# Graph network: counts built per sub-window of 4 nodes, one-hots made once per edge tile, slots addressed by register

## The edit

A sub-window is now 4 destinations, 392 joint columns in one PSUM bank; two sub-windows are evicted together. Each tile's one-hots are made once, in a ring of 8 slots: 392 joint columns (source window by the destination's low two bits) and 640 key columns (source remainder for each of up to 5 consecutive sub-windows). TensorE picks slot and key columns by registers: each sub-window begins with a product of the tile that the last one ended with, and steps on through further tiles in a loop. A small product marks that an eviction may start. The dense products of a window run as one run of 98 at the end of the other window of its pair. One run on a zeroed ring is added at the start.

```diff
-SUB = 8
-SETS = 4
-STRIDE = 1024
-TURNS = P // SUB
+SUB = 4
+PER_EVICT = 2
+TURNS = P // (SUB * PER_EVICT)
+TURNS_A_CHUNK = TURNS // 2
+CHUNK = TURNS_A_CHUNK * PER_EVICT
...
-MAIN = 2
-EXTRA = 1
+KEYS = 5
+KEY_COLUMNS = KEYS * P
+TILE_ROW = JOINT + KEY_COLUMNS + P
+TILE_RING = 8
...
 # GpSimd
+            pool.wait_ge(sub_ready, 1)
+            nc.gpsimd.memset(tile_words, 0.0).then_inc(ring_cleared, 1)
+            nc.gpsimd.memset(count_bytes[:, 1, :], 0.0).then_inc(ring_cleared, 1)
...
 # ScalarE, eviction
-                act.wait_ge(main_used, i * (2 * TURNS) + (h * TURNS + t + 1 + SETS))
+                act.wait_ge(counted, i * (2 * TURNS) + (h * TURNS + t + 1))
...
 # VectorE
-                    dve.wait_ge(main_used, s4 * SETS + (a + 1))
-                    tile_hots(src_main[a], iota_main, src_rem[:, bass.ds(t0, MAIN)])
-                    for k in range(MAIN):
-                        made = joint_hot(joint_main[a][k], sub, t0 + k)
-                    made.then_inc(main_ready, 1)
...
+            def make_tile():
+
+                t = dve.snap(tile, min_val=0, max_val=TILES - 1)
+                row = (t & (TILE_RING - 1)) * TILE_ROW
+
+                dve.wait_ge(tile_done, t + 1)
+                nc.vector.tensor_scalar(tile_ring[:, bass.ds(row, JOINT)], iota_tile[:, 0:JOINT], joint_of[:, bass.ds(t, 1)],
+                                        None, ALU.is_equal)
+                nc.vector.tensor_scalar(tile_ring[:, bass.ds(row + JOINT, KEY_COLUMNS)], iota_tile, key_of[:, bass.ds(t, 1)],
+                                        None, ALU.is_equal).then_inc(tile_ready, 1)
+                dve.reg_add(tile, tile, 1)
+
+            def chunk_tiles(j):
+                n = dve.snap(steps_regs[j], min_val=0, max_val=TILES - 1)
+                with dve.If(n > 0):
+                    with dve.Fori(0, n):
+                        make_tile()
...
 # TensorE
+            def tile_product(to, at, key_at, first):
+                return nc.tensor.matmul(to, tile_ring[:, bass.ds(at + key_at, P)], tile_ring[:, bass.ds(at, JOINT)],
+                                        start=first, stop=True, skip_group_check=not first)
+
+            def sub_product(to, steps):
+
+                pe.reg_alu(key, key, P, ALU.add)
+                pe.reg_alu(key, key, JOINT + KEY_COLUMNS, ALU.min)
+                tile_product(to, pe.snap(row, min_val=0, max_val=(TILE_RING - 1) * TILE_ROW),
+                             pe.snap(key, min_val=JOINT, max_val=JOINT + KEY_COLUMNS), True)
+                n = pe.snap(steps, min_val=0, max_val=TILES - 1)
+                with pe.If(n > 0):
+                    with pe.Fori(0, n):
+                        pe.reg_add(tile, tile, 1)
+                        t = pe.snap(tile, min_val=1, max_val=TILES - 1)
+                        at = pe.snap((t & (TILE_RING - 1)) * TILE_ROW)
+                        pe.wait_ge(tile_ready, t + 1)
+                        tile_product(to, at, JOINT, False).then_inc(tile_done, 1)
+                        pe.reg_mov(row, at)
+                        pe.reg_mov(key, JOINT)
...
+            def mark(a):
+
+                nc.tensor.matmul(ps_mark[a], iota16[:, 0:P], iota16[:, 0:4], start=True, stop=True).then_inc(counted, 1)
...
+                        pe.load(steps_regs, sub_steps[0:1, bass.ds((i * SLOTS + j) * CHUNK, CHUNK)])
+                        for u in range(TURNS_A_CHUNK):
+                            turn = j % 2 * TURNS_A_CHUNK + u
+
+                            pe.wait_ge(sub_copied, i * (2 * TURNS) + (h * TURNS + turn + 1))
+                            for a in range(PER_EVICT):
+                                sub_product(ps_count[turn % 2][:, a, :], steps_regs[u * PER_EVICT + a])
+                            if turn < TURNS - 1:
+                                mark(turn % 2)
+                                continue
+
+                            pe.wait_ge(dense_taken, i * 2 + (h + 1))
+                            pe.sem_inc(pe_turn, 1)
+                            dense_run(1 - h)
                         with pe.If(i < at.rounds):
                             whole_block(at, i, j, ps_more_fused[j % 2])
```

More of the change, by code:

```diff
@@ L27 @@
 I32 = mybir.dt.int32
+I16 = mybir.dt.int16
 ALU = mybir.AluOpType
@@ L65 @@
 EPS = 1e-5
-assert BLOCKS % SLOTS == 0 and SUB * WINDOWS <= STRIDE and (P // SUB) % SETS == 0 and WINDOWS % GROUP == 0 and GROUPS % 2 == 0 and HEAD % 2 == 0 and P // SUB // SETS == 4
+assert BLOCKS % SLOTS == 0 and JOINT <= 512 and WINDOWS % GROUP == 0 and GROUPS % 2 == 0 and HEAD % 2 == 0
+assert RING_WORDS + TILES <= HEAD_NODES and TILE_RING & (TILE_RING - 1) == 0
 def PROJECT(p):
@@ L103, in gnn_program @@
         sumT = sbuf("sumT", [P, SUMS])
[L104 to L110, removed]
+        tile_words = sumT[:, 0:RING_WORDS]
+        tile_ring = tile_words.bitcast(F16)
+        joint_of = sumT[:, RING_WORDS:RING_WORDS + TILES]
+        key_of = sbuf("key_of", [P, TILES])
         wide = sbuf("wide", [P, WINDOWS * 3 * D // 2])
@@ L154, in gnn_program @@
         split_low = [s[:, BLOCK_TILES * 2 * D:].rearrange("p (k n) -> p k n", n=D) for s in split]
-        range_p = cut(msg_flat, 0, 2 * BLOCKS)
-        range_p1 = cut(msg_flat, 2 * BLOCKS, 2 * BLOCKS)
+        clamped = cut(msg_flat, 0, BLOCKS)
+        lowest = cut(msg_flat, BLOCKS, BLOCKS)
+        highest = cut(msg_flat, 2 * BLOCKS, BLOCKS)
+        unordered = cut(msg_flat, 3 * BLOCKS, 1)
         stage_fn = sbuf("stage_fn", [P, 2, GROUP * P])
         stage_flat = stage_fn[:, :, :].rearrange("p h n -> p (h n)")
[L160 to L166, removed]
+        iota_tile = cut(stage_flat, 0, KEY_COLUMNS // 2).bitcast(F16)
         dst_lo = sumT[:, 0:TILES].bitcast(I32)
         dst_hi = sumT[:, TILES:2 * TILES].bitcast(I32)
[L169 to L172, removed]
+        tile_most = sumT[:, HEAD_NODES:HEAD_NODES + TILES]
+        tile_least = sumT[:, HEAD_NODES + TILES:HEAD_NODES + 2 * TILES]
+        tile_minus = sumT[:, HEAD_NODES + 2 * TILES:HEAD_NODES + 3 * TILES]
+        tile_base = dst_lo
+        sub_count = sumT[0:1, HEAD_NODES:HEAD_NODES + SUBS]
+        sub_end = sumT[0:1, HEAD_NODES + SUBS:HEAD_NODES + 2 * SUBS]
+        sub_tmp = sumT[0:1, HEAD_NODES + 2 * SUBS:HEAD_NODES + 3 * SUBS]
+        sub_first = sumT[0:1, 0:SUBS].bitcast(I32)
+        sub_last = sumT[0:1, SUBS:2 * SUBS].bitcast(I32)
         tmp = sbuf("tmp", [P, GROUP, D])
@@ L222, in gnn_program @@
         ps_deg = ps[:, 0, 0:WINDOWS]
-        ps_sub = ps[0:1, 4:6, 0:P // SUB // 2 * HEAD]
-        ps_count = [ps[:, 4 + 2 * a:6 + 2 * a, 0:JOINT // 2] for a in range(2)]
+        ps_sub = ps[0:1, 4:8, 0:P // SUB // 4 * HEAD]
+        ps_count = [ps[:, 4 + 2 * a:6 + 2 * a, 0:JOINT] for a in range(2)]
+        ps_mark = [ps[:, 5 + 2 * a, 508:512] for a in range(2)]
         ps_more_fused = [ps[:, a, 2 * MORE:3 * MORE] for a in range(2)]
@@ L248, in gnn_program @@
         sub_ready = sem("sub_ready")
[L249 to L254, removed]
+        tile_ready = sem("tile_ready")
+        tile_done = sem("tile_done")
+        counted = sem("counted")
+        ring_cleared = sem("ring_cleared")
         sub_copied = sem("sub_copied")
@@ L861, in _ @@
             settle()
+            nc.vector.tensor_scalar(tile_minus, dst_rel[:, :], -1.0, None, ALU.mult).then_inc(block_range, 1)
             then(nc.vector.tensor_copy(dst_rem, row_i[:, :]))
-            then(nc.vector.scalar_tensor_tensor(joint_of, dst_hi, float(STRIDE), dst_lo, ALU.mult, ALU.add))
             then(nc.vector.tensor_single_scalar(dst_i, dst_i, 7, ALU.logical_shift_right))
@@ L874, in _ @@
             settle()
-            then(nc.vector.tensor_copy(src_rem[:, :], row_i[:, :]))
-            then(nc.vector.scalar_tensor_tensor(joint_of, dst_i, float(SUB), joint_of, ALU.mult, ALU.add))
+            then(nc.vector.scalar_tensor_tensor(key_of[:, :], dst_hi, float(P), row_i[:, :], ALU.mult, ALU.add))
+            then(nc.vector.scalar_tensor_tensor(joint_of, dst_i, float(SUB), dst_lo, ALU.mult, ALU.add))
             settle()
@@ L904, in _ @@
                                          ALU.subtract))
-            then(nc.vector.tensor_tensor(span_f[:, :], range_p1[0:1, BLOCKS:], clamped[0:1, :], ALU.subtract))
+            then(nc.vector.tensor_tensor(span_f[:, :], highest[0:1, :], clamped[0:1, :], ALU.subtract))
             settle()
@@ L934, in _ @@
             dve.wait_ge(sub_counted, 1)
-            then(nc.vector.tensor_copy(sub_count.rearrange("a (w b s) -> a b s w", b=2, s=P // SUB // 2),
+            then(nc.vector.tensor_copy(sub_count.rearrange("a (w b s) -> a b s w", b=4, s=P // SUB // 4),
                                        ps_sub.rearrange("a b (s w) -> a b s w", w=HEAD)))
@@ L976, in _ @@
             then(nc.vector.reciprocal(dinv[:, :], root[:, :]))
[L980 to L991, removed]
-                dve.wait_ge(extra_used[a], turn)
-                tile_hots(src_extra[a], iota_main[:, :, 0:EXTRA], src_rem[:, bass.ds(t, EXTRA)])
```

(143 more changed lines are left out.)

115 lines of the change are left out of this document (52 added, 63 removed).

## What the kernel has to compute

```python
def _gcn_conv(x, W, b, src, dst, norm):
    h = x @ W
    return segment_sum(h[src] * norm[:, None], dst, N) + b      # norm = dinv[src] * dinv[dst]

h = relu(layernorm(x))
x = x + gcn3(relu(gcn2(relu(gcn1(h)))))                         # with self loops
h = relu(layernorm(x))
hv, filt = h @ W_pre.T + b_pre, edge_attr_50 @ W_rad.T + b_rad
x = x + silu(segment_sum(hv[src] * filt, dst, N) @ W_post.T + b_post)
```

## Where the time went without the edit

| what | value |
|---|---|
| time, median of 3 | 5848.98 us (5843.95 to 5850.11) |
| profiled execution: span | 5845.3 us |
| TensorE products / VectorE / ScalarE / GpSimd busy | 4378.9 / 2819.8 / 946.0 / 2940.3 us |
| stage from 606 to 2128 us (build and first layer), busy: TensorE / VectorE / ScalarE | 1249.8 / 1123.1 / 697.8 us |
| source one-hots (L695, VectorE, 1188 operations) | 394.8 us |
| joint one-hots (L986, VectorE, 1988 operations) | 890.9 us |
| evictions of counts (L591, ScalarE, 800 operations) | 657.1 us, 822 ns each |
| dense products of the first layer (L1395, 4900) | 422.4 us |

### One profiled run, no edit

The page is one execution under the profiler, slowest core; times in us unless marked ns, Lnnn a source line. Parts: engine busy times, 40 slices in busy tenths (PEclk is TensorE's granted clock), DMA queues, the critical chain, the costliest instruction groups (busy, mean ns, idle before and its releaser), DMA issues.

```text
span 5845.3 us, 111101 instructions
## 1 busy us (share of the span) xinstructions
PE 4378.9 (75%) x31388; PEld 3515.8 (60%) x31389; DVE 2819.8 (48%) x8076; ACT 946.0 (16%) x2182; POOL 2940.3 (50%) x3031
## 2 busy tenths in 40 slices
PE   4657777888888888999689995566666666666665
PEld 3432344555555568999689995455555555555555
DVE  8978777777777764222342223422222222222225
ACT  0011233444455541000110000100000000000002
POOL 0021234455400004777547774177777777777772
PEclk9989999999999987999689996566566666666665
DMA  1000111122211113555135552022222222222221
GB/s 35 0 28 16 43 45 60 60 70 65 72 57 68 68 46 125 178 177 175 24 126 180 179 179 43 29 46 47 46 47 46 47 46 47 46 47 47 46 47 32
DMA packets 158668, 407.12 MB, mean 70 GB/s; under 512 B 67564, under 2 KB 80940, under 8 KB 139124
## 3 DMA queue, kind: packets, MB, share of 16 engines
q1 hardware_dynamic: 62068, 305.32, 14.8%
q0 software_dynamic: 96256, 98.76, 8.8%
HBM read 307.53 MB, written 96.33 MB: 69 GB/s over the span
## 4 chain that ended last, share of the span: by engine, by line
PE 36%; POOL 26%; issue 20%; DVE 11%; DVEq 5%; DMA 1%; SPq 0%; ACT 0%; POOLq 0%; ACTq 0%
POOL rows_flat L511 26%; PE ps L1281 14%; PE ps L1261 6%; PE ps L1382 5%; PE ps L1395 5%; PE ps L1253 5%; DVE sumT L986 4%; DVE hot L699 2%; DVE stage_fn L695 1%; PE ps L1239 1%; DVEq L1061 1%; DVEq L695 1%; DVE hot L1219 1%; DVEq L986 1%; DVE hot L689 0%
## 5 line engine op out<-in xcount | busy, mean ns | idle before, releaser
L511 POOL DMA_INDIRECT rows_flat<-table,row_stage x3008 | 2895.4, 963 | 1723.4 <-issue 1611.5
L1261 PE MATMUL ps<-hot,msg_flat 128*64 128x160 f32 x3136 | 810.1, 446 | 716.5 <-DVE msg_flat L807 716.5
L1261 PEld LDWEIGHTS ps<-hot,msg_flat 128*64 128x64 f32 x3136 | 651.7, 216 | 831.2 <-issue 731.0
L1382 PE MATMUL ps<-sumT,stage_fn 128*128 128x392 f16 x3976 | 859.8, 336 | 334.0 <-DVE sumT L986 193.3
L986 DVE TENSOR_SCALAR sumT<-stage_fn,sub_start,sumT 128x784 f16<-128x784 f16 x1988 | 890.9, 481 | 5.4 <-issue 4.4
L1382 PEld LDWEIGHTS ps<-sumT,stage_fn 128*128 128x128 f16 x3976 | 311.8, 98 | 861.1 <-issue 563.4
L1281 PE MATMUL ps<-wide,ring 128*128 128x192 bf16 x9800 | 826.4, 247 | 0.0
L591 ACT ACTIVATE ring<-ps 128x784 fp8e4<-128x784 f32 x800 | 657.1, 822 | 1004.9 <-PE ps L1382 976.9
L1281 PEld LDWEIGHTS ps<-wide,ring 128*128 128x128 fp8e4 x9800 | 803.8, 98 | 22.7 <-issue 22.7
L689 DVE TENSOR_SCALAR hot<-iota,dst_rel 128x160 f32<-128x160 f32 x3008 | 702.1, 304 | 227.2 <-issue 183.6
L807 DVE TENSOR_TENSOR msg_flat<-rows_flat,ps 128x512 f32<-128x512 f32 x196 | 134.7, 687 | 1009.1 <-DMA rows_flat<-table,row_stage 1008.7
(11 more groups left out here) (146 smaller groups left out, 2145.4 us busy)
## 6 DMA issues: line engine op xcount, KB each, us to landing
ring<-counts SPq DMA_DIRECT2D x100, 1568.0 KB
counts<-ring SPq DMA_DIRECT2D x50, 1568.0 KB, 6.3
rows_flat<-table,row_stage POOLq DMA_INDIRECT x3008
ring<-in_radial SPq DMA_DIRECT2D x196, 200.0 KB
table<-node SPq DMA_DIRECT2D x56, 224.0 KB, 1.9
out<-node SPq DMA_DIRECT2D x13, 224.0 KB
ring<-in_dst SPq DMA_DIRECT2D x1, 784.0 KB
ring<-in_src SPq DMA_DIRECT2D x1, 784.0 KB
```

The source lines that it names most:

```text
L511: nc.gpsimd.indirect_dma_start(out=rows[:, j, k * D:(k + 1) * D], out_offset=None, in_=table[:, :], in_offset=bass.IndirectOffsetOnAxis(ap ...
L1261: s = nc.tensor.matmul(to, of, mats[:, k, :], start=(k == 0), stop=(k == BLOCK_TILES - 1))
L1382: m = nc.tensor.matmul(to[:, c, :], sources[:, :, k], joint[k][:, c * (JOINT // 2):(c + 1) * (JOINT // 2)], start=first, stop=True, skip_g ...
```

## Measured

The kernel now needs 26.6% more time.

The kernel became slower: 7399.51 us (7393.34 to 7404.47, 4 runs) against 5846.47 us (5828.47 to 5850.11, 4 runs), a ratio of 1.266 with a 95% interval of 1.2635 to 1.2686. That is 1553 us more, where 5940 us had been forecast with a range up to 6120.

The account below looks back on a forecast made before the run. TensorE's sequencer was to bound the count stage, no engine being full: late windows 70 us, middle 30, early 50, less 70 hidden, plus dense run 8 and ring clearing 3, about 90 us more: 5940 us, between 5750 and 6120.

Parts of the forecast that it names:

- The place: The stage that builds the counts, about 606 to 2128 us, where no engine is full and the change was to act.
- What goes away: Count stage: joint one-hots from 1286 to about 730 us busy; count products from 3976 to 1600 + 1118, some 200 us.
- the price of a sub-window and of a step: TensorE's sequencer in the count stage: about 0.4 us for a sub-window without a step, about 0.45 more for a step.
- The load: TensorE's load of sixteen registers in the count stage, put at 1.15 us, 100 times.
- The sum for a late window: Sixteen turns of 1.2 us, 19 us, with dense products 8.3 and loads 1: about 28 against 24.6 us.
- 70 us were to be had behind dense products and blocks: Count stage: issue hidden behind dense products and blocks, together with the freed VectorE, was to give 70 us back.
- The other side: Count stage: sequencer runs ahead, turns near 1.0 us, VectorE's waits vanish; 110 us shorter, to 5740 us; faster had chance 0.34.

## Looking back

### Why the prediction was wrong, step by step

The main cause is TensorE's instruction sequencer. The change gave every count product an address made in registers, every sub-window of 4 destinations a branch, and every edge tile a loop step. Counted in the traces of the stage, register operations, moves, branches, loads and semaphore entries of that sequencer rose from 6471 to 16589, and their durations from 714 to 1674 us. Before the change the stage took 1688 us and after it 3237. With products reading a fixed place instead of an address from registers the stage fell to 2045 us: 968 us of that went between the count products, where the register work was; 95 went in the holes behind dense products, where the loop's jump back became short again; and 124 went because the clock recovered. With 32-bit instead of 16-bit steps as well it fell to 1786. So of the 1549 us that the stage grew, 968 go with the register work of the addresses, 248 to 258 with the width of the loaded steps, about 95 with the long jump, and about 124 with the lower clock, which is a consequence of the holes; 98 us remain.

- **The place was right.** The forecast had all effects in the stage that builds the counts, and named the sequencer as what would bound it. Outside that stage the two kernels differ by 2 us. The direction was forecast too, but for 90 us of the 1553: a sum so small has its sign by little more than luck.
- **What goes away came.** 2718 count products in place of 3976 and 1119 tiles' one-hots, as forecast. VectorE's were busy 805 us against 730 estimated and 1286 before. Hardly any of it was on the path: VectorE then waited 2144 us for TensorE, and the count products some 90 us for VectorE.
- **The step that failed is the price of a sub-window and of a step.** The forecast said 0.4 us for a sub-window without a step and 0.45 for a step. The trace has 0.72 and 0.78 (0.98 for a further step of the same loop). Two things were missing. Durations of entries were added up as if they touched: in this trace a 35 ns move is followed by the next entry 58 ns after its end, a 175 ns register operation and a 215 ns branch too (50 ns where the next is a weight load), so each entry costs its duration and some 58 ns. And there were more entries than assumed: six register entries and a branch a step. The difference, 0.32 us for 1600 sub-windows, 0.33 for 922 first steps and 0.53 for 196 further ones, is some 920 us. The small product that marks a turn as ready had no price at all; it costs 0.12 us, 750 times, 93 us.
- **The load was mis-sized by its type.** 1.15 us was forecast for sixteen registers and 3.79 measured, a hundred times, or 265 us. The rows it came from were loads of 32-bit elements; with 32-bit elements the same load took 1.107 us and the kernel 244 us less. The Trainium skill (Runtime: NRT & Kernel Launch, Instruction fetch mechanics) puts a register load at about 200 ns a register, bulk loads included; here, from a table in SBUF, the 16-bit load is near it with 237, the 32-bit one at 69 is not, and the measurement decides. The sum for a late window also took 1 us for its loads, where two at the forecast price make 2.3; and it wrote 1.2 us for two sub-windows and 0.7 steps, which are 1.1 at its own prices (the trace has 0.8 steps a turn).
- **Little was hidden.** 70 us were to be had behind dense products and blocks. In the trace the register load behind a dense run starts at 3007.5 us, 0.9 us before the run's last weight load, and a hole of 3.27 us follows the run. That is all the overlap that a run gives, some 45 us for 50 runs.
- **A jump was missing.** The outer loop's jump back took 4.7 us in 24 of 25 rounds, 113 us in all, where it took 0.21 before. It is on the path: behind a late dense run the next count product starts 3.4 us after the last weight load, and 8.2 to 8.7 us where the jump lies between. It goes with the length of the loop's body: with fixed addresses, with one loop for all steps of a chunk, and with both, the body is shorter and the 24 jumps took 0.21 us; with the 32-bit steps alone, or with added products, they took 4.6 to 5.1. And it is a fetch of instructions: two packets of 16 KB start on the instruction queue q8 inside each long jump, 220 in the last 22 rounds, and none in these rounds of any kernel whose jump is short. The Trainium skill (same page, same section) has a taken branch whose target is outside the fetched pages wait for its page to be fetched; the trace agrees. At what length the body stops fitting was not measured.
- **The low clock had no place in the forecast, and its part is small.** The granted clock of the stage fell from 0.98 to 0.60. With four added products behind each count product, which brought it to 0.90 and the count products to 337 ns, the stage was 3181 us instead of 3237, and sub-windows without a step stayed 0.73 us apart. So the low clock follows from the holes and is not the cause; it cost some 137 us inside the runs of dense products and blocks, of which the added products took 81 back elsewhere.
- **The other side.** Had the sequencer run ahead, the time would have been 5740 us. With addresses in registers it never does for long: its entries fill the time from one count product to the next.

A late window (30 to 48) shows the sum. By the starts of its evictions it takes 55.4 us where 24.8 were taken before and 28 forecast: 32 sub-windows at 0.72 are 23.0, some 12.8 steps at 0.78 are 10.0, fifteen marks at 0.12 1.8, the dense run 9.6, the hole behind it 5.9 (the mean of 3.4 without the jump and 8.4 with it), and the load in the middle of the window 4.3, which makes 54.6 from medians.

Not settled is how the 968 us between count products divide between the sequencer's entries themselves and waits that sit on a register operation rather than on a product. With one loop for all steps of a chunk, no branch a sub-window and the addresses still in registers, the kernel took 6765 us where 6430 had been expected, and every second turn began 1 us late behind a register operation that held the wait for an eviction; this is part of it, but was not isolated. No run took the branches alone away.

### What to carry to other kernels

A product of 392 columns starts every 0.165 us, and one register operation with its gap costs over half of that: before an unrolled or doubled product is replaced by one that is addressed, counted and looped over by registers, count the sequencer's entries of one turn and price each at its duration plus the gap, not at its duration. Then compare that sum with the products of the same turn; if it is larger, saved products and one-hots buy nothing. Hold small tables that feed registers in 32 bits: sixteen registers took 1.1 us so and 3.8 in 16 bits. And see in the page's lines of the instruction queues whether a loop's body still stays loaded: 27 packets on q8 before, 268 after, and 4.7 us a round here.

### What the runs showed of the hardware

- A sequencer entry of TensorE (29 to 215 ns long) is followed by the next 58 ns after its end in the median, at either granted clock, and a weight load 50 ns after it.
- A load of registers costs 69 ns a register from 32-bit elements (1.107 us for sixteen) and 237 ns from 16-bit ones (3.79 us).
- Four added products of 116 columns behind each of 2718 count products did not lengthen the way from one sub-window to the next (0.73 us); the stage grew shorter by 56 us at a clock of 0.90.
- The jump back of a loop takes 0.21 us, or 4.5 to 5.1 us with two 16 KB packets of instructions fetched inside it, once the body is long enough: a late round executed 827 entries of TensorE before, products and weight loads both counted, and about 985 with one loop a chunk, both with the short jump, and about 1130 after, with the long one.
